# Relative attention with one head per row group: mixed product groups, six banks ahead of the first slot, 288 of 384 columns stored

## Chip, cores and metric

One Trainium2 chip, one of its NeuronCores. The metric is the device time of one execution in microseconds (us), median over runs. All data is float32.

## What is computed

Four blocks over x, [8, 256, 128]; each adds an attention and a feed-forward part to x. The change lies in the attention of the last block, relative attention with 16 heads of 8 channels:

```python
q, k, v = heads(xn @ Wq), heads(xn @ Wk), heads(xn @ Wv)
r = (rel_pos_emb[idx] @ Wr).reshape(2 * L - 1, NUM_HEADS, DEPTH).transpose(1, 0, 2)
AC = jnp.einsum('bhld,bhmd->bhlm', q + u_bias[None, :, None, :], k)
BD = jnp.einsum('bhld,hrd->bhlr', q + v_bias[None, :, None, :], r)
score = (AC + _rel_shift(BD)) / jnp.sqrt(jnp.float32(DEPTH))
attn = jax.nn.softmax(score, axis=-1)
out = jnp.einsum('bhlm,bhmd->bhld', attn, v)
return out.transpose(0, 2, 1, 3).reshape(B, L, D_MODEL) @ Wo + bo
```

`_rel_shift` takes from row l of BD (511 columns) the 256 columns that begin at 255 - l.

## The kernel before

The program runs its stages one after the other. The second to last is `wide_attention(core, False)`. Its work is cut into 64 **units**, eight for each of eight sequences (a sequence is called a batch here): a unit is one half t of the queries (128 rows) and four heads. Heads have 8 channels, padded to 32 partitions, so four heads share the 128 partitions: one head in each **row group** of 32 rows of TensorE's array. Matmuls in different row groups can run side by side. Before, a unit takes two of the four row groups (`rows`) and two head quadruples (`hqs`).

A unit goes through these steps:
- `relative` (TensorE, L1604): four table products, [128 queries x 384 columns] each, one PSUM bank each. ACT (L1776, three of the four) and DVE (L1933, the fourth) copy them to the SBUF tile `raw`.
- `store` (L1740) writes `raw` to DRAM on SP's queue, `fetch` (L1749) reads it back skewed into `rel`; this is the shift.
- `score` (L1623): four score matmuls into two PSUM banks. `add_relative` (DVE): one addition of `rel` over 1024 columns (L1882), then the maximum of each row (L1885); GpSimd subtracts it (L1842).
- `turn_probs` (L1632): eight transposes, four to a bank, in two banks; ACT takes the exponential (L1771, `exps`).
- `weigh` (L1648): eight matmuls with the values, each into 32 PSUM partitions, that is one **column group** of the array.

All engines run the same loop over **slots** n, in the order of the code. Slot n does the scores of unit n, the transposes of unit n-2 (XL), the weighing of unit n-3 (WL) and the table products of unit n+6 (AHEAD). Slots -7 to -1 are a prologue, with table products alone. Once per batch come **side tasks** at the end of a slot: q (L1574, evicted by DVE L1872 and L1874), k (L1582, ACT), v (L1593, ACT), and twice `turn_back` (L1658, then DVE's `normal`, L1903 and L1907), once per half `turn_out` (L1664, ACT), and `project_out` (L1670, DVE's `residual` L1914). Table products and side tasks share two PSUM banks in turn: a task waits until the task two before it has been evicted (`bank_free`). TensorE and the others execute strictly in the order written, so a wait holds back all that follows on that engine.

Of the kernel before, what the change touches and what calls it, by code (L numbers as in the profile page):

```python
# [16 lines left out]
ACT = mybir.ActivationFunctionType  # L17
AX = mybir.AxisListType

P = 128  # L20
BATCH, LEN, DIM = 8, 256, 128
TOK = BATCH * LEN
BANK = 512
# [22 lines left out]
class Stage:  # L46
# [20 lines left out]
    def sem(self, name):  # L67
        if name not in self.sems:
            self.sems[name] = self.ctx.enter_context(self.nc.semaphore(f"{self.tag}_{name}"))
        return self.sems[name]  # L70
# [16 lines left out]
def cols(i, width, size=None):  # L87

    return bass.ds(i * width, size or width)

def over(ap, *dims):

    return bass.AP(ap.tensor, ap.offset, [list(ap.ap[0])] + [list(d) for d in dims])
# [1367 lines left out]
    st.clear()  # L1462

def wide_attention(core, causal):

    nc, psum = core.nc, core.psum
    H, DH, ROW = 16, 8, 32
    scale = 1.0 / float(np.sqrt(DH))
    src = core.xn if causal else core.h  # L1470
    SCORES, SIDE, TURN, WEIGHED, BACK = 0, 2, 4, 6, 7
    AHEAD, RAW, REL, W3 = 6, 3, 8, 384
    BF16 = mybir.dt.bfloat16

    units = []
# [7 lines left out]
    N, PER = len(units), len(units) // BATCH  # L1483
    last_of = {(b, t): max(n for n, u in enumerate(units) if u[:2] == (b, t)) for b in range(BATCH) for t in range(2)}
    FIRST = -4 if causal else -AHEAD - 1
    XL, WL = 2, 3

    side = {n: [] for n in range(FIRST, N + 8)}
# [15 lines left out]
    order = [task for n in range(FIRST, N + 8) for task in side[n]]  # L1504

    def side_bank(task):
        return SIDE + order.index(task) % 2

    with Stage(core) as st:
        sem = st.sem  # L1510

        def freed(task):
            kind, i, j = task
            if kind == "r":
                return (sem("raw_act"), 3 * i + j + 1) if j < 3 else (sem("raw_dve"), i + 1)
            if kind == "q" or kind == "k" and not causal:
                return sem(kind + "_kept"), 2 * i + j + 1
            if kind == "turn":
                return sem("oT"), 2 * i + j + 1
            return sem({"lat": "lat", "k": "k_kept", "v": "v_kept", "out": "done"}[kind]), i + 1  # L1520

        qu = st.sb("qu", [P, 2, 4, LEN])
        kS = st.sb("kS", [P, 2, 1 if causal else 4, LEN])
        vp = st.sb("vp", [P, 2, 2, 1 if causal else H, ROW])
        sp = st.sb("sp", [P, 3, 2, BANK])
        prT = st.sb("prT", [P, 2, 8, P])
        mx = st.sb("mx", [P, 3, 8])
        oA = st.sb("oA", [P, 2, BANK])
        inv = st.sb("inv", [P, 2, H])
        o = st.sb("o", [P, 2, P])  # L1530
        oT = st.sb("oT", [P, 2, LEN])
        KD = P // 2 if causal else P
        wq = st.sb("wq", [KD, H, ROW])
        wk = st.sb("wk", [KD, 4 if causal else H, ROW])
        if causal:
            w = core.c["l2_w"]
# [3 lines left out]
        else:  # L1540
            w = core.c["l3_w"]
            wr = st.sb("wr", [P, H, ROW])
            rS = st.sb("rS", [P, 4, BANK])
            qv = st.sb("qv", [P, 2, 4, LEN])
            bias = st.sb("bias", [P, 4, 2])
            raw = st.sb("raw", [P, RAW, 4, W3])
            rel = st.sb("rel", [P, REL, 2, BANK])
# [175 lines left out]
        def sync(sp_):  # L1723
            if causal:
                return
            sp_.wait_ge(sem("bias_zero"), 1)
            spread = core.dram["l3_cols"].rearrange("(q r d) c -> r d q c", q=4, r=4)
            for r in range(4):
                sp_.dma_start(bias[ROW * r:ROW * r + DH, :, :], spread[r, :, :, 0:2]).then_inc(sem("bias"), 16)

            def row(u):
                b, t = units[u][:2]
                return core.rel_d[2 * b + t:2 * b + t + 1, :], u % 4

            def store(u):
                row_u, k = row(u)
                sp_.wait_ge(sem("raw_act"), 3 * u + 3)
                sp_.wait_ge(sem("raw_dve"), u + 1)
                dst = row_u.rearrange("a (p n) -> (a p) n", p=P)
                sp_.dma_start(dst[:, 4 * k * W3:4 * (k + 1) * W3],  # L1740
                              raw[:, u % RAW, :, :].rearrange("p h n -> p (h n)")).then_inc(sem(f"stored{u % RAW}"), 16)

            def fetch(u):
                row_u, k = row(u)
                sp_.wait_ge(sem(f"stored{u % RAW}"), 16 * (u // RAW + 1))
                if u >= REL:
                    sp_.wait_ge(sem("added"), u - REL + 1)
                skew = row_u[:, P - 1:P - 1 + P * (core.rel_pitch - 1)].rearrange("a (p n) -> (a p) n", p=P)
                sp_.dma_start(rel[:, u % REL, :, :].rearrange("p e (c n) -> p (e c) n", c=2),  # L1749
                              skew[:, 4 * k * W3:4 * (k + 1) * W3].rearrange("p (h n) -> p h n", h=4)[:, :, 0:LEN]  # L1750
                              ).then_inc(sem(f"rel{u % REL}"), 16)

            for u in range(N + 1):
                if u < N:
                    store(u)
                if u >= 1:
                    fetch(u - 1)

        def keep_raw(engine, u, j):
            engine.wait_ge(sem("product"), 4 * u + j + 1)  # L1760
            if u >= RAW:
                engine.wait_ge(sem(f"stored{u % RAW}"), 16 * (u // RAW))
            c, e = divmod(j, 2)
            return raw[:, u % RAW, 2 * e + c, :], psum[:, side_bank(("r", u, j)), 0:W3]
# [68 lines left out]
        def gpsimd(pool):  # L1833
            pool.memset(vp[:, :, :, :, :], 0.0).then_inc(sem("v_zero"), 1)
            pool.wait_ge(sem("v_zero"), 1)
            pool.memset(vp[:, :, :, :, DH:DH + 1], 1.0).then_inc(sem("v_ones"), 1)
            if causal:
                return
            for n in range(N):
                pool.wait_ge(sem("max"), n + 1)  # L1840
                at = sp[:, n % 3, :, :].rearrange("p e (c k) -> p (e c) k", c=2)
                pool.tensor_tensor(at, at, over(mx[:, n % 3, 0:4], [1, 4], [0, LEN]), ALU.subtract  # L1842
                                   ).then_inc(sem("centred"), 1)
# [313 lines left out]
```

## Time and profile before

| | |
|---|---|
| runs shown | 4092.51 us median of 3 (4085.04 to 4098.07) |
| profiled execution | 4100.97 us, span 4099.2 us |
| TensorE, busy share of the span | 86% |
| VectorE (DVE) | 57% |
| ScalarE (ACT) | 43% |
| GpSimd (POOL) | 37% |
| the stage that changes | about 3471 to 3882 us, a tenth of the span |

Busy shares of the whole span say which engine is loaded on average; what a stage waits for is read from that stage's own rows. In a timeline row stand start, duration, engine, line, operation, output <- inputs, shapes, count, and in brackets the idle time ahead of it. PE is TensorE. A float32 matmul shows as two records, a transpose as one.

### The profile page before, as it was taken

To read this page: it belongs to the slowest core of one execution; us is meant where nothing else is said; L and a number is where in the kernel's file an instruction comes from. 1 tells how busy PE (TensorE), PEld (TensorE's weight loads), DVE (VectorE), ACT (ScalarE), POOL (GpSimd) and SP (SyncE) were. 2 spreads that over 40 slices of the span, in tenths; PEclk is the share of its full clock that TensorE was granted. 3 is DMA by queue.
4 is the path that set the end of the run, shared out by engine and by line. 5 is a ranking of instruction groups with operands and counts; after the bars stand their busy time and mean duration, and the time that the engine had idled before them with its cause. 6 is when DMAs were issued, how large, how long until landed. Compare 5 with 4: busy or idle time off the path is not lost. (4 is left out here: it accounts for less than half of the span.)

```text
span 4099.2 us, 101798 instructions
## 1 busy us (share of the span) xinstructions
PE 3545.1 (86%) x41208; PEld 2121.7 (52%) x41208; DVE 2337.1 (57%) x3832; ACT 1781.6 (43%) x3420; POOL 1515.9 (37%) x2566
## 2 busy tenths in 40 slices
PE   6998767879889799789889889978988988999888
PEld 3443554535456466456546535545654554555633
DVE  4334445647445577377567657747746754455533
ACT  2223223435323366366446546636645643455412
POOL 0000004516100187177357538708726750233300
PEclk7998878989979899999999989999999998799899
DMA  1110001000000111111111011101111100676421
GB/s 59 48 48 32 0 0 31 20 26 22 15 1 1 38 34 31 34 33 32 36 31 32 24 43 32 33 31 35 33 33 32 32 22 22 222 234 216 151 71 67
DMA packets 114591, 198.81 MB, mean 48 GB/s; under 512 B 20080, under 2 KB 77744, under 8 KB 110896
## 3 DMA queue, kind: packets, MB, share of 16 engines
q1 hardware_dynamic: 111184, 190.53, 15.5%
q8 instruction: 335, 5.49, 0.6%
q10 hardware_dynamic: 2928, 1.61, 0.1%
q14 instruction: 144, 1.18, 0.1%
HBM read 89.44 MB, written 51.51 MB: 34 GB/s over the span
## 5 line engine op out<-in xcount | busy, mean ns | idle before, releaser
L1075 PE MATMUL psum<-s_wqkv,s_hT 128*128 128x512 f32 x1344 | 717.7, 623 | 105.1 <-DVE s_hT L1365 86.7
L1318 POOL TENSOR_TENSOR s_cs<-s_cs,s_sn 128x512 f32<-128x512 f32 x448 | 569.1, 1272 | 261.7 <-DVE s_sn L1393 257.0
L1346 POOL TENSOR_TENSOR s_qn<-s_cs,s_rn 128x512 f32<-128x512 f32 x448 | 458.2, 1045 | 3.8 <-PE psum L1082 1.9
L1388 DVE TENSOR_TENSOR s_cs<-psum,s_tab 128x512 f32<-128x512 f32 x448 | 306.9, 685 | 65.8 <-issue 31.8
L1237 ACT ACTIVATE s_sq<-psum 128x512 f32<-128x512 f32 x448 | 267.4, 597 | 164.2 <-PE psum L1075 162.2
L1313 POOL MEMSET s_kT<- 128x256 f32 (+1 forms) x8 | 2.9, 365 | 875.4 <-POOLq L84 875.4
L1075 PEld LDWEIGHTS psum<-s_wqkv,s_hT 128*128 128x128 f32 x1344 | 215.8, 198 | 183.7 <-DVE s_hT L1365 93.7
L1393 DVE TENSOR_TENSOR s_sn<-psum,s_tab 128x512 f32<-128x512 f32 x448 | 305.3, 681 | 0.0
L1398 DVE TENSOR_REDUCE s_ss<-s_sq 128x8 f32<-128x512 f32 x448 | 303.2, 677 | 0.0
L1114 PE MATMUL psum<-s_kT,s_qT 64*32 64x64 f32 (+1 forms) x13312 | 227.0, 233 | 86.5 <-issue 79.0
L1272 ACT ACTIVATE s_va<-psum 64x256 f32<-64x256 f32 x768 | 288.7, 376 | 14.6 <-PE psum L1075 8.0
L1406 DVE TENSOR_REDUCE s_mx<-psum 128x8 f32<-128x512 f32 (+1 forms) x224 | 172.0, 768 | 204.1 <-PE psum L1114 204.1
L273 POOL MEMSET s_ones<- 128x128 f32 x13 | 2.7, 204 | 757.6 <-POOLq L84 757.6
L579 DVE TENSOR_TENSOR s_hid<-s_sg,psum 128x512 f32<-128x512 f32 x168 | 115.6, 688 | 285.7 <-PE psum L530 285.7
L1153 PE MATMUL psum<-s_oT,s_wo 128*128 128x256 f32 x896 | 232.7, 405 | 24.9 <-ACT s_oT L1283 24.9
L553 ACT ACTIVATE s_sg<-psum 128x512 f32<-128x512 f32 x168 | 100.3, 597 | 334.4 <-PE psum L525 334.3
L1243 ACT ACTIVATE s_prT<-psum 128x512 f32<-128x512 f32 x256 | 152.3, 595 | 209.6 <-PE psum L1096 209.3
L1283 ACT ACTIVATE s_oT<-psum 128x512 f32<-128x512 f32 x224 | 133.9, 598 | 239.3 <-PE psum L1146 239.3
L1114 PEld LDWEIGHTS psum<-s_kT,s_qT 64*32 64x32 f32 (+1 forms) x13312 | 178.2, 108 | 104.3 <-issue 89.5
L1153 PEld LDWEIGHTS psum<-s_oT,s_wo 128*128 128x128 f32 x896 | 169.7, 199 | 111.0 <-issue 90.5
L1842 POOL TENSOR_TENSOR s_sp<-s_sp,s_mx 128x1024 f32<-128x1024 f32 x64 | 121.1, 1893 | 279.1 <-DVE s_mx L1885 279.1
L1258 ACT ACTIVATE s_kT<-psum 128x512 f32<-128x512 f32 x224 | 134.1, 599 | 189.8 <-PE psum L1089 189.8
(340 smaller groups left out, 7324.8 us busy)
## 6 DMA issues: line engine op xcount, KB each, us to landing
rel_d<-s_raw SPq DMA_DIRECT2D x64, 768.0 KB, 4.0
s_vb<-s_va SPq DMA_DIRECT2D x576, 65.0 KB, 2.0
s_rel<-rel_d SPq DMA_DIRECT2D x64, 512.0 KB, 5.1
s_cb<-comb_d SPq DMA_DIRECT2D x18, 1024.0 KB, 6.3
s_wqkv<-in_l_wqkv SPq DMA_DIRECT2D x7, 1536.0 KB, 6.7
s_vb<-s_va SPq DMA_DIRECT2D x48, 130.0 KB, 2.3
s_vb<-s_va SPq DMA_DIRECT2D x192, 32.5 KB, 1.8
s_wo<-in_l_wo SPq DMA_DIRECT2D x7, 512.0 KB, 6.8
```

Source lines behind the costliest of these rows:

```text
L1075: pe.matmul(psum[:, bank, :], hT[:, b % 2, cols(t, P)], wqkv[:, cols(kind * G + g, BANK)], start=True, stop=True).then_inc(sem(name), 1)
L1114: mm = pe.matmul(psum[W * w:W * w + W, SCORES + e, cols(j, KW)], qT[rows, u % 2, j, cols(w, W)], kT[rows, (u // 2) % 2, j, t * P + W * w:t ...
L1153: mm = pe.matmul(psum[:, V, 0:LEN], wo[:, 4 * g + i, :], oT[:, j % 2, i, :], start=(i == 0), stop=(i == 3))
L1237: act.activation(sq[:, kind, :], psum[:, (Q, K)[kind], :], ACT.Square).then_inc(sem(name), 1)
L1243: act.activation(prT[:, u % 2, cols(i, BANK)], psum[:, TURN, :], ACT.Exp, scale=8.0).then_inc(sem("probs"), 1)
L1272: last = act.activation(va[DH * e:DH * e + DH, r, :].rearrange("p (c j d) -> p c j d", c=2, j=4)[:, c, :, 0:DH], psum[DH * c:DH * c + DH, ...
L1318: pool.tensor_tensor(cs[:, kind, u % 3, :], cs[:, kind, u % 3, :], sn[:, kind, u % 2, :], ALU.add).then_inc(sem(name), 1)
L1346: pool.tensor_tensor(qn[:, kind, u % 2, :].rearrange("p (h d) -> p h d", h=8), cs[:, kind, u % 3, :].rearrange("p (h d) -> p h d", h=8), o ...
L1388: dve.tensor_tensor(cs[:, kind, u % 3, :].rearrange("p (h d) -> p h d", h=8), x, over(tab[:, t, 2 * kind, :], [0, 8], [1, DH]), ALU.mult)
L1393: dve.tensor_tensor(y.rearrange("p h (f d) -> p h f d", f=2), swapped, over(tab[:, t, 2 * kind + 1, :], [0, 8], [hd, 2], [1, hd]), ALU.mul ...
L1398: dve.tensor_reduce(ss[:, (u // 2) % 2, u % 2, 8 * kind:8 * kind + 8], sq[:, kind, :].rearrange("p (h d) -> p h d", h=8), AX.X, ALU.add).t ...
L1406: dve.tensor_reduce(mx[:, u % 2, :].rearrange("p (j e) -> p j e", e=2), bank_scores(), AX.X, ALU.max).then_inc(sem("max"), 1)
```

## The change

`wide_attention` with `causal` false now calls a new function, `relative_attention`, written out for this case; the causal use is untouched. What differs from the code before:

- A unit is (b, t, hq): one head in each of the four row groups (was: two heads in each of two row groups).
- Scores go to four banks instead of two. The transposes have one bank instead of two. The bank of `turn_back` is now one of the two side banks.
- A slot is written as: two scores and two table products in four distinct row groups, four transposes, the other two scores and two products, four transposes, then eight weighing matmuls whose outputs go round the four column groups (before: round two).
- DVE adds in two halves of 512 columns, each on its own two banks; `top` (the maximum) comes at the end of DVE's slot, behind `normal` and `query`; the copy of a product to `raw` comes first. For the first five units DVE copies two of four products.
- AHEAD is 5 (was 6). Tasks ahead of slot 0 go round six banks. q is made in two slots, one half each.
- `store` issues four DMAs, one for each 32 rows of queries, of 288 columns per head (the columns that the skewed read touches), instead of one DMA of 384.

```diff
+    SCORES, SIDE, TURN, WEIGHED = 0, 4, 6, 7
+    AHEAD, RAW, REL, W3 = 5, 3, 8, 384
+    units = [(b, t, hq) for b in range(BATCH) for t in range(2) for hq in range(4)]
+    RAW_ORDER = (2, 3, 0, 1)
...
+        side[b * PER - AHEAD - 2] += [("q", b, 0)]
+        side[b * PER - AHEAD - 1] += [("q", b, 1)]
...
+    banks = [i % 6 if i < EARLY else SIDE + i % 2 for i in range(len(order))]
...
+    def on_vector(u):
+        return (1, 3) if u < AHEAD else (1,)
...
+                row = ROW * RAW_ORDER[j]
+                pe.matmul(psum[:, side_bank(("r", u, j)), 0:W3], qv[row:row + ROW, b % 2, hq, cols(t, P)],
+                          rS[row:row + ROW, hq, P - P * t:P - P * t + W3], start=True,
+                          stop=True).then_inc(sem("product"), 1)
...
+                for e in range(2):
+                    if s_on:
+                        mm = score(n, c, e)
+                    if r_on:
+                        relative(u, 2 * c + e)
...
+                for s in range(2):
+                    for r in range(4):
+                        c, e = divmod(r, 2)
+                        mm = pe.matmul(psum[ROW * r:ROW * r + ROW, WEIGHED, cols(hq, P)], vp[:, b % 2, s, 4 * hq + r, :],
+                                       prT[:, n % 2, 4 * e + 2 * c + s, :], start=(s == 0), stop=(s == 1),
+                                       skip_group_check=True)
...
+                products(n, u, 0)
+                if 0 <= n - XL < N:
+                    turn_probs(n - XL, 0)
+                products(n, u, 1)
+                if 0 <= n - XL < N:
+                    turn_probs(n - XL, 1)
+                if 0 <= n - WL < N:
+                    weigh(n - WL)
...
+                for i in range(4):
+                    rows, span = cols(i, ROW), bass.ds(P - ROW - ROW * i, LEN + ROW)
+                    sp_.dma_start(dst[rows, 4 * k:4 * k + 4, span], raw[rows, u % RAW, :, span]
+                                  ).then_inc(sem(f"stored{u % RAW}"), 16)
...
+                for i in on_vector(u) if 0 <= u < N else ():
+                    dst, at = keep_raw(dve, u, i)
+                    dve.tensor_copy(dst, at).then_inc(sem("raw_dve"), 1)
+                if 0 <= n < N:
+                    add_relative(n, 0)
+                    add_relative(n, 1)
...
+                for kind, b, j in side[n]:
+                    if kind == "q":
+                        query(b, j)
+                if 0 <= n < N:
+                    top(n)
...
 def wide_attention(core, causal):
+
+    if not causal:
+        return relative_attention(core)
```

TensorE's order in one slot of the middle of the stage, before, from the slot's scores to the side task (here q):

```order
L1623 MATMUL psum<-s_kS,s_qu 128x256
L1604 MATMUL psum<-s_rS,s_qv 128x384
L1623 MATMUL psum<-s_kS,s_qu 128x256
L1604 MATMUL psum<-s_rS,s_qv 128x384
L1623 MATMUL psum<-s_kS,s_qu 128x256 x2
L1632 MATMUL psum<-c_ident,s_sp 128x128 x4
L1604 MATMUL psum<-s_rS,s_qv 128x384 x2
L1632 MATMUL psum<-c_ident,s_sp 128x128 x4
L1648 MATMUL psum<-s_prT,s_vp 32x128 x8
L1574 MATMUL psum<-stream_h,s_wq 128x256 x4
```

And the same place in the changed kernel (L1599 is `score`, L1581 `relative`, L1619 the transposes, L1632 `weigh`, L1557 q):

```order
L1599 MATMUL psum<-s_kS,s_qu 128x256
L1581 MATMUL psum<-s_rS,s_qv 128x384
L1599 MATMUL psum<-s_kS,s_qu 128x256
L1581 MATMUL psum<-s_rS,s_qv 128x384
L1619 MATMUL psum<-c_ident,s_sp 128x128 x4
L1599 MATMUL psum<-s_kS,s_qu 128x256
L1581 MATMUL psum<-s_rS,s_qv 128x384
L1599 MATMUL psum<-s_kS,s_qu 128x256
L1581 MATMUL psum<-s_rS,s_qv 128x384
L1619 MATMUL psum<-c_ident,s_sp 128x128 x4
L1632 MATMUL psum<-s_prT,s_vp 32x128 x8
L1557 MATMUL psum<-stream_h,s_wq 128x256 x2
```

The last two products, which stood alone between the transposes, now stand with the last two scores; q comes in halves, the other half a slot later.

DVE's order around q, before:

```order
L1882 TENSOR_TENSOR s_sp<-psum,s_rel 128x1024
L1885 TENSOR_REDUCE s_mx<-s_sp 128x4
L1933 COPY s_raw<-psum 128x384
L1872 TENSOR_TENSOR s_qv<-psum,s_bias 128x512
L1874 TENSOR_TENSOR s_qu<-psum,s_bias 128x512
L1872 TENSOR_TENSOR s_qv<-psum,s_bias 128x512
L1874 TENSOR_TENSOR s_qu<-psum,s_bias 128x512
```

and in the changed kernel (L1857 is the copy to `raw`, L1825 the additions, L1814 and L1816 q, L1830 `top`):

```order
L1857 COPY s_raw<-psum 128x384
L1825 TENSOR_TENSOR s_sp<-psum,s_rel 128x2x256 x2
L1814 TENSOR_TENSOR s_qv<-psum,s_bias 128x512
L1816 TENSOR_TENSOR s_qu<-psum,s_bias 128x512
L1830 TENSOR_REDUCE s_mx<-s_sp 128x4
L1857 COPY s_raw<-psum 128x384
L1825 TENSOR_TENSOR s_sp<-psum,s_rel 128x2x256 x2
L1814 TENSOR_TENSOR s_qv<-psum,s_bias 128x512
L1816 TENSOR_TENSOR s_qu<-psum,s_bias 128x512
L1830 TENSOR_REDUCE s_mx<-s_sp 128x4
```

The maximum of a slot, and the copy of the next slot behind it, now stand behind the eviction of q (and, in other slots, behind `normal`).

## Rows read from the trace of the kernel before

**Rows 1.** Windows: the prologue, one batch, another batch (PE, PEld, DVE, ACT, POOL busy, clock, DMA, GB/s)
```profile
3470.00:3514.00 44.00, 36.80 (x89) 18.45 (x89) 10.67 (x22) 11.37 (x23) 2.01 (x2) 0.66 0.43 144
...
3615.90:3660.99 45.09, 43.32 (x354) 26.43 (x353) 27.33 (x34) 24.24 (x47) 15.14 (x8) 1.00 0.72 234
...
3709.01:3757.16 48.15, 46.15 (x354) 27.76 (x353) 27.44 (x34) 24.30 (x47) 15.14 (x8) 0.93 0.68 219
```

**Rows 2.** Timeline of PE: pieces of slots at full clock
```profile
3576.94 0.48 PE L1623 MATMUL psum<-s_kS,s_qu 32*128 32x256 f32 x1
...
3578.01 0.66 PE L1632 MATMUL psum<-c_ident,s_sp 128*128 128x128 f32 x4
...
3848.80 0.97 PE L1604 MATMUL psum<-s_rS,s_qv 32*128 32x384 f32 x4
3849.70 0.66 PE L1632 MATMUL psum<-c_ident,s_sp 128*128 128x128 f32 x4
3850.28 1.07 PE L1648 MATMUL psum<-s_prT,s_vp 128*32 128x128 f32 x16
3851.28 1.13 PE L1623 MATMUL psum<-s_kS,s_qu 32*128 32x256 f32 x8
```

**Rows 3.** Timeline, all engines: q at the end of a slot
```profile
3707.09 1.59 PEld L1574 LDWEIGHTS psum<-stream_h,s_wq 128*128 128x128 f32 x8 [0.20 <-issue]
...
3709.01 0.69 PE L1623 MATMUL psum<-s_kS,s_qu 32*128 32x256 f32 x2
3709.47 0.68 DVE L1872 TENSOR_TENSOR s_qv<-psum,s_bias 128x512 f32<-128x512 f32 x1
3710.06 0.68 DVE L1874 TENSOR_TENSOR s_qu<-psum,s_bias 128x512 f32<-128x512 f32 x1
...
3710.89 0.56 PE L1604 MATMUL psum<-s_rS,s_qv 32*128 32x384 f32 x1 [1.18 <-DVE s_qu L1874]
```

**Rows 4.** Timeline, all engines: a slot behind `turn_back`
```profile
3696.78 0.66 PE L1658 MATMUL psum<-c_ident,s_oA 128*128 128x128 f32 x4
...
3698.58 0.58 PE L1604 MATMUL psum<-s_rS,s_qv 32*128 32x384 f32 x1 [0.30 <-DVE s_raw L1933]
```

**Rows 5.** Groups by line: count | busy us, mean ns | idle before
```profile
L1882 DVE TENSOR_TENSOR s_sp<-psum,s_rel 128x1024 f32<-128x1024 f32 x64 | 78.4, 1225 | 115.4 <-PE psum L1623 115.4
L1885 DVE TENSOR_REDUCE s_mx<-s_sp 128x4 f32<-128x1024 f32 x64 | 78.1, 1220 | 2.2
...
L1933 DVE COPY s_raw<-psum 128x384 f32<-128x384 f32 x64 | 35.2, 549 | 27.1 <-PE psum L1604 27.0
```

**Rows 6.** Page, part 5: narrow matmuls of the local attention, columns as above
```profile
L1114 PE MATMUL psum<-s_kT,s_qT 64*32 64x64 f32 (+1 forms) x13312 | 227.0, 233 | 86.5 <-issue 79.0
```

**Rows 7.** Timeline of PE: pieces of a slot at the low clock
```profile
3664.52 1.83 PE L1604 MATMUL psum<-s_rS,s_qv 32*128 32x384 f32 x4
3666.28 1.11 PE L1632 MATMUL psum<-c_ident,s_sp 128*128 128x128 f32 x4
3667.32 1.92 PE L1648 MATMUL psum<-s_prT,s_vp 128*32 128x128 f32 x16
```

**Rows 8.** Timeline, all engines: first table product, first score, first addition
```profile
3482.63 0.91 PE L1604 MATMUL psum<-s_rS,s_qv 32*128 32x384 f32 x4 [1.81 <-DVE s_qu L1874]
...
3510.83 0.63 PE L1623 MATMUL psum<-s_kS,s_qu 32*128 32x256 f32 x1
...
3514.21 1.23 DVE L1882 TENSOR_TENSOR s_sp<-psum,s_rel 128x1024 f32<-128x1024 f32 x1 [1.79 <-PE psum L1623]
```

**Rows 9.** Page, part 6: DMA issues, KB each, median us to landing
```profile
rel_d<-s_raw SPq DMA_DIRECT2D x64, 768.0 KB, 4.0
...
s_rel<-rel_d SPq DMA_DIRECT2D x64, 512.0 KB, 5.1
```

**Rows 10.** DMA of SP's queue, 3600 to 3800 us: packets, MB, share of 16 engines
```profile
q1 hardware_dynamic: 22842, 44.53, 68.6%
```

**Rows 11.** The same, 2500 to 2600 us (local attention, copies from 32 partitions)
```profile
q1 hardware_dynamic: 2496, 3.07, 12.7%
```

326 lines of the change are left out of this document (added).

## The prediction

> **What bounds the kernel now.** First the windows, to see which engine is full in the stage that changes. In one batch of eight slots (45.09 us) TensorE is busy 43.32 us, DVE 27.33, ACT 24.24, GpSimd 15.14 [rows 1]: the stage is TensorE's, and it must be read from TensorE's own order. So next the timeline of TensorE. A slot at the full clock is a fixed sequence [rows 2]: the mixed part (four scores, two products) from 3576.94 to 3578.01, 1.07 us; four transposes 0.59; the two lone products 3848.80 to 3849.70, 0.90; four transposes 3849.70 to 3850.28, 0.58; weighing 3850.28 to 3851.28, 1.00. Together 4.14. Eight of them are 33.1 of a batch's 45.1 us; the rest is side tasks and waits.
>
> The timeline shows what those are. q takes 3707.09 to 3709.01, 1.92 us. The next slot's scores start, and its first product then waits until 3710.89 for DVE's last addition to q [rows 3], 1.88 lost. Behind `turn_back` (0.59) the second product of the next slot starts at 3698.58, 1.80 after the turn began, against 0.59 otherwise: it waits for a bank that DVE copies only after `normal` [rows 4]. In the same way I read from the starts of the parts, over a batch: side tasks q 1.92, k 1.82, v 0.64, `turn_back` 2 x 0.59, `turn_out` 2 x 0.26, `project_out` 0.54, together 6.6; waits for q 1.9, behind the two `turn_back` 2 x 0.98, behind `turn_out` 2 x 0.2, k 0.5, v 0.3, together 5.1. 33.1 + 6.6 + 5.1 = 44.8, against 45.09 measured [rows 1]. The reading holds.
>
> Two more things. Some batches take 48.15 us, at a mean clock of 0.93 [rows 1]: a stretch of 6.8 us at the lower level (1.2 GHz), where transposes take 1.04 for 0.59 and the two products 1.76 for 0.90 [rows 7]. It costs 3.06; four of the batches have it. And the prologue, from the first product to the first score, lasts 3482.63 to 3510.83, 28.2 us, for 24 products [rows 8], at a clock of 0.66 [rows 1]: two banks, so every pair waits for its copies.
>
> **The change part by part.** *The mixed parts.* Scores of one head and products of another go to four distinct row groups. Row groups run side by side: in the mixed part 4 scores and 2 products take 1.07, and its length is that of one row group's own work, two scores (a lone product pair needs 0.90, one product's own length 0.85 and 0.05 of stagger [rows 2]). After, each row group has either one product or one score per part, so a part lasts as long as a product: 0.85, taken from the pair; the lower bound is the same, since a product's 384 columns do not shrink. Two parts 1.70, before 1.97.
>
> *Weighing.* Outputs go round four column groups instead of two. With two, 16 records take 1.00 [rows 2], of which about 0.87 is the two groups' eight records in turn and 0.13 start and end. With four I take 0.44 + 0.13 = 0.57. The bounds: 1.00 if two at a time stays the limit, 0.57. I take 0.57, because the local attention's matmuls of 64 rows x 32 columns, spread over all column groups, take 227.0/13312 = 17 ns each [rows 6]. A record of 128 columns here takes 0.109, so one of 64 would take 54 ns by itself: at least three run at once there.
>
> So a slot is 2 x 0.85 + 2 x 0.59 + 0.57 = 3.45: 0.69 less, 5.5 per batch.
>
> *The single transpose bank* waits for an exponential of 0.6 us between the two groups of transposes; the second mixed part (0.85) lies there. No cost, except in the last slots, which have no products: about 0.1 per slot and 0.7 per slot of the drain, +1.5 in all with the drain's weighing shorter.
>
> *Waits in a slot.* A product's bank is free again 0.85 + 0.55 copy [rows 5] + about 0.1 after its start, 1.5; the second part starts 1.44 after the first. +0.05 a slot. DVE: copy 0.55, two half additions (half of 1.225 each, with a start of their own, 0.69), maximum 1.22 [rows 5]: 3.1 of 3.5. But it is nearly a ring: second scores, addition, maximum, copy, second products. 1.0 until the scores are there, then 0.7 + 1.15 + 0.6 = 3.45 to 3.5. DVE has no slack left, so whatever is put between addition and maximum delays TensorE in full.
>
> *And that is where `query` and `normal` now stand.* q halves: the four additions before ended 3.80 after q began, and were 0.59 apart [rows 3]; two fewer gives 2.6. The half's matmuls are 0.96. The next slot's second product (bank, first half) or first product (q itself, second half) waits 2.6 - 0.96 = 1.6; the maximum and the copy behind it add 0.1. Twice: 3.4 per batch, before 1.9. Behind `turn_back` the side bank is free 1.3 after the turn's start (1.80 less the copy [rows 4]), then maximum and copy hold the second part until 3.0: 0.98 lost, as before, twice. Behind `turn_out`, k and v the same bank waits as before, but they are no longer covered by the second pair of scores: 0.43 x 2, 0.75, 0.54, in all 2.15, before 1.2. Waits per batch: 3.4 + 1.96 + 2.15 + 0.3 = 7.8, before 5.1.
>
> A batch is 8 x 3.45 + 6.6 + 7.8 = 42.0, less 0.2 where a wait covers another: 41.8. That is 3.3 less than 45.1; the slots' gain of 5.5 is given back by 2.2 through DVE. From slot 4 to slot 58 there are 6.75 batches: **-22**.
>
> *Prologue.* Five units in place of six, four row groups, six banks. The clock stays low: per unit 1.7 (the pair's 1.76 [rows 7]), 8.5, then k 3.8 and v 0.7 at that clock: 13. The ring of three `raw` buffers gives a second bound: unit 3 is copied once unit 0 is stored, 2.8 + four issues of 0.34 + 4.0 landing [rows 9] = 8.1, and unit 4 follows by 11. `rel` of unit 0 lands at 8.1 + 5.1 [rows 9] = 13.4; the first addition comes 3.4 behind the first score [rows 8]. So the first score is at 13 (12 to 16) instead of 28.2: **-15**. Slots 0 to 3, 27 us now, are a little shorter, -2 (0 to -5). One unit's products move behind the prologue, slot 58: **+1**. The drain **+1.5** less 1.
>
> Sum: -22 - 15 - 2 + 1 + 0.5 = -37.5, say -38. It is made against the profiled execution, 4100.97, which becomes 4063; the median of the runs is 4092.51, so the forecast for it is 4092.5 - 38 = **4055**. A difference of about 0.3%, 12 us, is what a measurement of this kernel can tell from none.
>
> *Stores.* 590 KB instead of 786 KB per unit, but in pieces of 1152 bytes from 32 partitions each. SP issues five DMAs per slot, 1.8 us of 5.2. Now a batch moves its data with 0.73 of the DMA engines' time [rows 1]; 0.686 x 16 x 200 us for 44.53 MB is 49 us of engine time per MB [rows 10]. The local attention's copies, also from 32 partitions, cost 0.127 x 16 x 100 / 3.07 = 66 [rows 11]. With 1.11 MB per unit that is 3.4 to 4.6 us of 16 engines in a slot of 5.2: hidden. A unit is fetched four slots ahead of its use, 20 us, and needs about 11.
>
> **The rivals.** *DMA becomes the bound.* A store's engines may get in each other's way, since all read from 32 partitions at once; if stores cost twice the 49, a unit takes (2 x 0.59 + 0.52) x 49 / 16 = 5.2 us, the whole slot, and fetches come late in the slots that are shorter. I put half of the steady gain on it: 4077. For it: [rows 11] is a third dearer than [rows 10]. Against: that row is still well below double. 
>
> *Weighing stays two at a time.* +0.43 x 64 = 27: 4082 less some DVE waits that it covers, 4078. Against it [rows 6], though in other shapes. 0.11.
>
> *DVE is the bound in every slot.* If each half addition costs 0.8 instead of 0.69, the ring is 3.7 and every slot pays 0.2: +13, 4068. 0.12.
>
> *Slower: the clock.* What decides is how often TensorE falls to 1.2 GHz. Now it does so four times in the stage, each time in the slots with the idle 1.18 behind q [rows 3], and pays 3.06. After, there are two such waits per batch, each a little shorter (about 0.8 and 1.1 idle), and the weighing between them is brief. The gain is gone when twelve more stretches of 6.8 us are low; with twenty more, half of the stage, it is 4092 - 38 + 61 = 4115. Against: the wait of 1.18 did it in four of seven batches only, the waits behind `turn_back` never, and the shorter ones fill less of a slot. 0.08.
>
> **How the numbers follow.** Forecast with its own range 4037 to 4068: 0.59, rivals 0.10, 0.11, 0.12, 0.08. Faster by over 0.3% (below 4080): the forecast, the DVE ring, most of weighing, half of DMA: 0.82. Within 0.3%: 0.09. Slower: 0.09. Range 4036 (no low stretch in the stage, -12, and a prologue of 11) to 4083, which leaves out the clock case and part of DMA.
>
> **What would show it.** In the profile after: products and scores of one part starting within 0.05 us, parts 0.85 long; 16 weighing records in 0.57; first score 13 us behind the first product; two waits of TensorE for q per batch (DVE `qu`), each above 1 us; DVE idle mostly 0 ahead of `top`; stores landing in 4 to 5 us; batches of 42 us, 45 where the clock dips. I am wrong if TensorE waits for `rel`, if weighing takes 1.0, if batches stay at 45 at the full clock, or if the clock in the stage falls below 0.85.

## The result and the profile after

The changed kernel takes 4071.14 us, the median of 8 runs (4054.79 to 4083.74); before, 4098.25 beside it (8 runs, 4085.04 to 4109.48). The ratio is 0.9932, interval 0.991 to 0.9955: **faster by 27 us**, 0.7%. The forecast was 4055 with a range of 4036 to 4083.

The profiled execution is the fastest of the eight: 4054.79 us, span 4053.0, against 4100.97 before. So its own difference of 46 us flatters the change. From the page, part 1 and part 6:

```profile
PE 3498.8 (86%) x41208; PEld 2080.9 (51%) x41208; DVE 2344.2 (58%) x3901; ACT 1771.1 (44%) x3415; POOL 1516.6 (37%) x2566
...
rel_d<-s_raw SPq DMA_DIRECT2D x256, 144.0 KB, 2.6
s_rel<-rel_d SPq DMA_DIRECT2D x64, 512.0 KB, 4.6
```

The windows of the kernel after, one batch and then the whole stage, from the first table product to the first matmul of what follows (columns as in [rows 1]):

```profile
3537.93:3580.00 42.07, 40.68 (x353) 22.80 (x352) 27.98 (x41) 22.87 (x47) 15.14 (x8) 1.00 0.82 214
...
3474.71:3835.45 360.74, 342.52 (x2809) 192.34 (x2809) 224.58 (x329) 183.35 (x372) 121.14 (x64) 0.93 0.74 199
```

and the same stage of the kernel before:

```profile
3482.63:3882.50 399.87, 382.76 (x2808) 231.60 (x2809) 217.27 (x260) 194.42 (x377) 121.12 (x64) 0.90 0.65 211
```

A batch at the full clock went from 45.09 [rows 1] to 42.07 us. The forecast said 41.8. The stage is 39 us shorter, and it begins 7.9 us earlier, which is work ahead of it that the change does not touch. That much is scatter: in the twelve profiles of the whole program shown below the stage begins anywhere from 3467.4 to 3490.1 us. It is one reason why the medians differ by less than the profiles; the other is the clock inside the stage (`again`, below).

The timeline of TensorE after, in one batch, first behind q's first half, then behind its second half and in the slots that follow (a "mixed part" is four scores and products together; a slot has two):

```profile
3537.94 0.69 PE L1599 MATMUL psum<-s_kS,s_qu 32*128 32x256 f32 x3
...
3539.38 0.91 PE L1581 MATMUL psum<-s_rS,s_qv 32*128 32x384 f32 x2 [0.54 <-DVE s_qu L1816]
3540.22 0.66 PE L1619 MATMUL psum<-c_ident,s_sp 128*128 128x128 f32 x4
...
3585.04 1.13 PE L1557 MATMUL psum<-stream_h,s_wq 128*128 128x256 f32 x4
3586.10 0.69 PE L1599 MATMUL psum<-s_kS,s_qu 32*128 32x256 f32 x2
3587.64 0.56 PE L1581 MATMUL psum<-s_rS,s_qv 32*128 32x384 f32 x1 [0.85 <-DVE s_qu L1816]
...
3588.50 0.66 PE L1619 MATMUL psum<-c_ident,s_sp 128*128 128x128 f32 x4
3589.08 0.48 PE L1599 MATMUL psum<-s_kS,s_qu 32*128 32x256 f32 x1
...
3590.10 0.66 PE L1619 MATMUL psum<-c_ident,s_sp 128*128 128x128 f32 x4
3590.68 0.64 PE L1632 MATMUL psum<-s_prT,s_vp 128*32 128x128 f32 x16
3591.26 0.66 PE L1641 MATMUL psum<-c_ident,s_oA 128*128 128x128 f32 x4
3591.84 0.48 PE L1599 MATMUL psum<-s_kS,s_qu 32*128 32x256 f32 x1
...
3593.43 0.66 PE L1619 MATMUL psum<-c_ident,s_sp 128*128 128x128 f32 x4
```

Weighing runs from 3590.68 to 3591.26, 0.58 where [rows 2] has 1.00. The mixed part behind q's second half takes 3586.10 to 3588.50, 2.40 us. One without a wait takes 0.86; no slot of this kernel has one, it is read from the batch of `best` below, from the slot behind v. So 1.54 is lost behind q's second half, 1.43 behind its first half (about 3537.93 to 3540.22), and 0.73 behind `turn_back` (3591.84 to 3593.43). The second mixed part of a slot takes 3589.08 to 3590.10, 1.02; over a batch it takes 0.97 to 1.01 in every slot.

The timeline of all engines at the beginning of the stage, answering to [rows 8]:

```profile
3474.71 4.49 PE L1581 MATMUL psum<-s_rS,s_qv 32*128 32x384 f32 x24 [1.81 <-DVE s_qu L1816]
...
3476.78 4.19 SPq L1702 DMA_DIRECT2D rel_d<-s_raw  x8
...
3486.40 0.48 PE L1599 MATMUL psum<-s_kS,s_qu 32*128 32x256 f32 x1 [0.79 <-DVE s_raw L1857]
...
3488.21 0.56 DVE L1857 COPY s_raw<-psum 128x384 f32<-128x384 f32 x1 [1.86 <-DMA rel_d<-s_raw]
3488.69 0.68 DVE L1825 TENSOR_TENSOR s_sp<-psum,s_rel 128x512 f32<-128x512 f32 x1
```

First score 11.7 us behind the first product (28.2 before), first addition 14.0 (31.6 before). Eight issues of store DMAs take 4.19 us of SP, 0.52 each.

### The profile page after: what moved, and what is told of

Its sections match the earlier page's. It is cut to its first block and busy times, and to the rows that moved or that the text cites. A ratio compares the mean times of both kernels' runs of the same rounds, so it can differ in the third digit from the quotient of the medians.

```text
span 4053.0 us, 102058 instructions
## 1 busy us (share of the span) xinstructions
PE 3498.8 (86%) x41208; PEld 2080.9 (51%) x41208; DVE 2344.2 (58%) x3901; ACT 1771.1 (44%) x3415; POOL 1516.6 (37%) x2566
```

## The experiments

All kernels but `last_before` differ from the changed kernel by the edit shown. "Batch" is the length of a batch at the full clock; "low" is an estimate of what the stage loses to the lower clock, each window's time multiplied by one minus its granted clock (it counts waits inside a low stretch as well); "stage less low" is the rest. Ratios are to the kernel before, run on the same chip.

| kernel | us (range) | ratio | batch | stage | low | stage less low |
|---|---|---|---|---|---|---|
| before | 4098.25 (4085.04 to 4109.48) | 1 | 45.09 | 399.9 | 38.9 | 361.0 |
| after | 4071.14 (4054.79 to 4083.74) | 0.9932 [0.991, 0.9955] | 42.07 | 360.7 | 26.2 | 334.5 |
| again | 4065.16 (4038.23 to 4074.92) | 0.9903 [0.9874, 0.9933] | 42.07 | 371.3 | 36.6 | 334.7 |
| weigh_two | 4054.96 (4048.76 to 4078.23) | 0.9905 [0.988, 0.9929] | 42.10 | 366.2 | 31.5 | 334.7 |
| store_one | 4053.48 (4042.87 to 4071.06) | 0.989 [0.9866, 0.9914] | 42.07 | 367.1 | 36.2 | 330.9 |
| prologue_two | 4072.86 (4066.45 to 4079.07) | 0.9932 [0.9913, 0.9952] | 42.08 | 377.4 | 37.2 | 340.2 |
| weigh_half | 4082.98, one run | | 45.46 | 375.1 | 11.1 | 364.0 |
| weigh_half_again | 4073.8 (4061.17 to 4084.82) | 0.9939 [0.9917, 0.9961] | 45.46 | 376.4 | 11.1 | 365.3 |
| top_first | 4063.71 (4058.62 to 4076.37) | 0.992 [0.9902, 0.9939] | 42.00 | 363.3 | 30.1 | 333.2 |
| side_first | 4032.42 (4020.5 to 4046.82) | 0.9845 [0.9822, 0.9867] | 39.23 | 333.7 | 14.3 | 319.4 |
| side_top | 4041.35 (4027.34 to 4053.28) | 0.9868 [0.9847, 0.9889] | 40.91 | 339.6 | 10.4 | 329.2 |
| best | 4019.69 (4012.43 to 4034.88) | 0.9814 [0.9786, 0.9842] | 37.64 | 319.8 | 10.2 | 309.6 |

### again: the changed kernel once more

No edit. 

> The changed kernel once more, unchanged. Theory A: the stage is shorter by about 39 us in any execution, as in the first profile (first table product to the start of the experts: 399.9 us before, 360.7 after), and what differs from run to run is the clock elsewhere: the second profile shows 359 to 365 us again, and the ratio over more rounds moves from 0.993 towards 0.991. Rival B: the stage itself varies with the clock and was lucky in the first profile: 365 to 375 us here, ratio 0.993 to 0.994.

Ratio 0.9903, and stage less low within 0.2 us of the first profile. But the stage itself took 371.3 instead of 360.7: the same instructions met other clocks. So the stage came out as rival B had it, though the ratio came nearer to A's. Windows of `again`: the stage, a batch, and the batch with the longest low stretch.

```profile
3481.40:3852.70 371.30, 352.55 (x2808) 198.01 (x2809) 224.75 (x329) 183.86 (x372) 121.14 (x64) 0.90 0.72 193
...
3620.60:3665.80 45.20, 43.81 (x356) 24.52 (x352) 27.98 (x42) 23.11 (x48) 15.14 (x8) 0.92 0.74 198
...
3709.40:3761.50 52.10, 50.71 (x359) 28.10 (x353) 28.22 (x42) 23.39 (x48) 15.14 (x8) 0.77 0.64 172
```

So one batch of one kernel takes 42.07, 45.20 or 52.10 by the clock alone. Two single profiles cannot be compared by their stage; "stage less low" and the full-clock batch can. Cut finer, the last of these batches shows where the clock falls:

```profile
3720.00:3724.00 4.00, 4.00 (x40) 2.32 (x37) 1.85 (x3) 2.45 (x5) 1.86 (x1) 1.00 0.93 275
3724.00:3728.00 4.00, 3.46 (x23) 1.57 (x21) 3.47 (x5) 1.08 (x2) 0.97 (x1) 1.00 0.95 270
3728.00:3732.00 4.00, 4.00 (x28) 2.49 (x24) 0.70 (x2) 2.07 (x5) 0.92 (x1) 0.57 0.48 127
```

The window from 3724 holds a wait for q (PE busy 3.46 of 4.00); behind it the granted clock is 0.57, which is mostly the lower level.

### weigh_two: the order of the weighing matmuls

```diff
-                for s in range(2):
-                    for r in range(4):
-                        c, e = divmod(r, 2)
+                for c in range(2):
+                    for s, e in ((0, 0), (0, 1), (1, 0), (1, 1)):
+                        r = 2 * c + e
```

> The eight weighing matmuls go round two column groups and then the other two, as far as they stand next to each other, all else as changed. Column groups run side by side: weighing 0.57 -> about 1.0 us, a batch 42.1 -> 45.5, the stage +27 us, so 0.4 us per slot, and little of it hidden. Rival (DVE's ring is the true bound): the weighing is hidden behind DVE in the slots that wait, stage +10 us or less.

Timeline of TensorE:

```profile
3568.32 0.66 PE L1632 MATMUL psum<-s_prT,s_vp 128*32 128x128 f32 x16
```

Weighing takes 0.59, as in the changed kernel, and a batch 42.10. That the four groups are asked for two at a time in the program's order changes nothing: a batch of 45.5 was expected and did not come. The next edit brings it.

### weigh_half and weigh_half_again: two column groups

The same loop as above, and the outputs go to two column groups at a time, in two halves of columns; heads thereby land in other places of the output.

```diff
+                        g = 2 * (hq // 2) + r % 2
-                        mm = pe.matmul(psum[ROW * r:ROW * r + ROW, WEIGHED, cols(hq, P)], vp[:, b % 2, s, 4 * hq + r, :],
+                        mm = pe.matmul(psum[ROW * g:ROW * g + ROW, WEIGHED, cols(2 * (hq % 2) + r // 2, P)], vp[:, b % 2, s, 4 * hq + r, :],
```

> The outputs of a unit's eight weighing matmuls go to two column groups of PSUM instead of four (which two alternates with hq), so that the heads of the output are permuted: the result is not the reference's. Theory: column groups, not the order of the instructions, let the weighing matmuls run side by side: the 16 records take 1.0 us instead of 0.57, a batch at the full clock 42.07 -> 45.3. Rival (what sets the length is the number of records, or loading of weights): 0.6 us, as in the run with the order changed alone.

Timeline and windows of `weigh_half`:

```profile
3589.53 1.07 PE L1633 MATMUL psum<-s_prT,s_vp 128*32 128x128 f32 x16
```
```profile
3539.90:3585.36 45.46, 44.07 (x354) 26.22 (x353) 28.04 (x42) 22.93 (x47) 15.16 (x8) 1.00 0.74 197
```

Weighing is back at 1.00, and every batch pays 3.4 for it: 45.46, longer than before the change. Yet the stage, 375.1, was only some 4 to 14 us longer than in the two profiles of the changed kernel, because all six later batches took 45.46 with no low stretch. Low is 11.1, against 26.2 and 36.6. One profile could be chance; here is the same kernel with eight timed runs.

> The kernel of weigh_half once more, timed. It weighs in two column groups, so a batch at the full clock takes 3.4 us more (45.46 against 42.07), 23 us over the stage. Theory: the longer weighing keeps TensorE's clock up behind the waits for q: again no low stretch in the six batches, low-clock loss in the stage about 11 us against 26 to 37 of the changed kernel, so the whole is slower than the changed kernel by only 5 to 12 us. Rival (the lack of low stretches was chance): some batches take over 47 us, and the whole is 23 us slower.

Again all six batches are 45.46 or 45.47 and low is 11.1. The median is 4073.8 against 4071.14 and 4065.16. The slower weighing is 27 us more of TensorE's work (0.42 in each of 64 slots), and the stage less low is 29 to 31 us longer; the medians are 3 to 9 us longer, and the intervals of the ratios overlap. In the profiles low is 15 to 25 us more with four column groups (26.2, 36.6, 31.5 and 30.1 in `after`, `again`, `weigh_two` and `top_first`, all with a batch of 42.0 to 42.1) than with two. So half or more of what the faster weighing saves is paid back in low-clock stretches.

### store_one: one store DMA of 384 columns

```diff
-                for i in range(4):
-                    rows, span = cols(i, ROW), bass.ds(P - ROW - ROW * i, LEN + ROW)
-                    sp_.dma_start(dst[rows, 4 * k:4 * k + 4, span], raw[rows, u % RAW, :, span]
+                sp_.dma_start(dst[:, 4 * k:4 * k + 4, :], raw[:, u % RAW, :, :]
```

> Stores as one DMA of 384 columns again, all else as changed. Theory: stores are hidden in both forms; stage within 2 us, except the prologue, where the store stands on the path of the raw ring (one issue instead of four, but more bytes): -2 to +3 us. Rival (ports of 32 partitions bind): the kernel becomes faster by 5 us or more, and landings fall below 4.0 us.

DMA of SP's queue from 3530 to 3800 us (packets, MB, share of 16 engines), first after, then `store_one`:

```profile
q1 hardware_dynamic: 54931, 55.44, 77.8%
```
```profile
q1 hardware_dynamic: 32332, 63.39, 71.8%
```

The stores of 288 columns move fewer bytes and take *more* engine time: 0.778 x 16 x 270 / 55.44 = 60.6 us per MB, against 48.9 here and 49 in [rows 10]. The packets of these two windows tell the kinds apart: a store's packet of 1152 bytes takes 71.3 ns on average, 61.9 us per MB, where the large store has 49.4; and the fetches' packets of 1024 bytes become dearer with it, 59.2 ns against 49.0, though the fetch is the same. The batch is 42.07 in both, so nobody waits for it in the steady part. Stage less low is 3.6 us shorter with one store, and the first addition comes 13.2 behind the first product, 14.0 after. The median is 12 to 18 us below those of the changed kernel, but `weigh_two`, whose stores are the changed kernel's, is as low. The ratio's interval overlaps those of both runs of the changed kernel: whether one store is faster stays open.

### prologue_two: two banks ahead of slot 0, and one copy on DVE

```diff
-    banks = [i % 6 if i < EARLY else SIDE + i % 2 for i in range(len(order))]
+    banks = [i % 2 if i < EARLY else SIDE + i % 2 for i in range(len(order))]
...
-        return (1, 3) if u < AHEAD else (1,)
+        return (1,)
```

> Tasks ahead of slot 0 in two banks, and DVE copying one of four products there, all else as changed. Theory: the prologue lasts 4.5 us per unit again, first product to first score about 22 us instead of about 11: +9 to +12 us, all in the prologue. Rival (the gain of the prologue comes from AHEAD 5 and the mixed row groups alone): +0 to +4 us.

The timeline of TensorE has the first product and the first score at

```profile
3482.85 0.91 PE L1581 MATMUL psum<-s_rS,s_qv 32*128 32x384 f32 x4 [1.81 <-DVE s_qu L1816]
...
3507.43 0.79 PE L1599 MATMUL psum<-s_kS,s_qu 32*128 32x256 f32 x1 [0.58 <-ACT s_raw L1738]
```

24.6 apart, 12.9 more than with six banks. The steady batches are unchanged (42.08). Stage less low rises by 5.7 only, because 5.9 of the 12.9 is low clock ahead of the first score (9.3 here, 3.4 in `after`). The stage as a whole is 6 to 17 us longer than in the two profiles of the changed kernel. In the median, 1.7 to 7.7 us are left, less than the 9 to 12 expected, and the intervals overlap. The run changes the banks and DVE's second copy together, so it doesn't tell their shares.

### top_first: the maximum ahead of `normal` and `query`

```diff
                     add_relative(n, 1)
+                    top(n)
...
                     if kind == "q":
                         query(b, j)
-                if 0 <= n < N:
-                    top(n)
```

> DVE takes the maximum of a slot ahead of normal and query, all else as changed. The prediction says that the slots' gain is given back because these stand between addition and maximum. If that is the cause, each q slot becomes about 1.2 us shorter and each slot behind the turn 0.3: a batch 42.1 -> 39.0. Rival: TensorE waits for the eviction itself (bank and q), which does not start earlier, since q's matmuls end later than the maximum would: 41.6 to 42.1 per batch, no change of the whole.

```profile
3578.70:3620.70 42.00, 40.62 (x357) 22.71 (x352) 28.45 (x42) 22.85 (x48) 15.15 (x8) 1.00 0.81 214
```

42.00 against 42.07: no effect. The place of the maximum in DVE's order is not what holds TensorE. DVE's own waits in a batch of `after` (us in total, times, longest) say why. Ahead of `query` (s_qv) and of `normal` (s_inv) it stands idle until the side task's matmuls are done, 1.6 and 1.2 us each time, and the maximum of 1.2 fits in there.

```profile
DVE s_qv L1814 <- PE psum L1557: 3.3, 2, 1.6
...
DVE s_inv L1836 <- PE psum L1641: 2.3, 2, 1.2
```

### side_first and side_top: the side task ahead of the weighing

```diff
-                if 0 <= n - WL < N:
-                    weigh(n - WL)
                 for task in side[n]:
...
+                if 0 <= n - WL < N:
+                    weigh(n - WL)
```

The side task goes ahead of the weighing, so 0.57 us of TensorE's work stands between it and the next slot; DVE's and ACT's orders are unchanged. `side_top` has this and the edit of `top_first`.

> TensorE does the side task of a slot ahead of the weighing instead of behind it, all else as changed. If the waits are for evictions of side tasks, the weighing (0.57) now covers that much of each: q slots -0.45 each, behind the turn back -0.37, behind turn_out -0.42, v -0.5, k -0.57: a batch 42.1 -> 38.5, the stage -24 us. Rival (DVE's ring of addition, maximum and copy binds in all slots): a batch stays above 41.

> Both of the two edits above together. If evictions are what TensorE waits for, it equals side_first within 0.5 us per batch, or is slightly below, because the copy no longer waits for the maximum; if the place of the maximum matters more once the weighing covers part of the wait, a batch comes to 37.5.

Windows of one batch, `side_first`, then `side_top`:

```profile
3569.60:3608.83 39.23, 38.49 (x354) 22.16 (x353) 27.95 (x42) 22.54 (x48) 15.16 (x8) 1.00 0.84 229
```
```profile
3559.90:3600.81 40.91, 39.83 (x354) 22.35 (x352) 28.23 (x42) 22.55 (x48) 15.14 (x8) 1.00 0.83 220
```

Two lines moved give 2.84 us per batch, nearly as much as the whole change did (3.02), and no batch of the six has a low stretch: low is 14.3. The ratio is 0.9845. The batch was expected at 38.5. The parts that came out otherwise are k, which now waits for `residual` (2.41 us where it took 1.82), and the mixed part behind v (1.90, was 1.38). The waits of TensorE for q in a batch (PE and PEld, its weight loads, see the same waits), after and then `side_first`, with DVE's two waits from above:

```profile
PE psum L1581 <- DVE s_qu L1816: 1.4, 2, 0.8
...
PEld psum L1581 <- DVE s_qu L1816: 1.1, 1, 1.1
```
```profile
DVE s_qv L1814 <- PE psum L1557: 2.0, 2, 1.0
...
DVE s_inv L1836 <- PE psum L1641: 1.0, 2, 0.5
...
PEld psum L1581 <- DVE s_qu L1816: 0.6, 1, 0.6
...
PE psum L1581 <- DVE s_qu L1816: 0.3, 1, 0.3
```

In `side_top` the maximum ahead of `normal` and `query` costs 1.68 per batch, which neither of the two expectations had. DVE's idle time ahead of the evictions is now 1.0 (q) and 0.5 (`turn_back`), so a maximum of 1.2 makes them late by 0.2 and 0.7; the mixed parts became longer by 0.18 twice and 0.66 twice, together 1.68. So the maximum behind the side tasks' evictions costs nothing in the changed kernel and is needed as soon as the weighing is moved.

### best: two more side tasks moved

To `side_first` two edits are added: ACT evicts v ahead of its eviction of the weighed outputs, and DVE does `residual` in the slot of `project_out`, ahead of the maximum, instead of at the start of the next slot.

```diff
+                for task in side[n]:
+                    if task[0] == "v":
+                        keep_value(task)
...
-                for kind, b, j in side[n - 1] if n > FIRST else []:
-                    if kind == "out":
-                        residual(b)
...
+                    elif kind == "out":
+                        residual(b)
```

> side_first, and two evictions moved: ACT evicts v ahead of the accumulated outputs, and DVE adds the projected output to x in the slot of project_out instead of the next. In side_first the slot behind v pays 0.9 us and k in its slot 0.6. Theory: both go, a batch 39.23 -> 37.9, the stage -9 us. Rival (DVE's ring takes up what is freed): 39.0 or more.

```profile
3529.50:3567.14 37.64, 37.37 (x354) 21.97 (x352) 27.95 (x42) 22.65 (x48) 15.14 (x8) 1.00 0.87 245
```

The expectation was 37.9. The two parts named above are what went: k takes 1.82 again, and the mixed part behind v 0.86. TensorE is busy 37.37 of 37.64 us, all six later batches take 37.63 to 37.65, and the kernel 4019.69 us: 0.9814 of before, 45 to 51 us below the two medians of the changed kernel. The slot behind q's second half in the timeline of `best`:

```profile
3548.42 0.65 PE L1632 MATMUL psum<-s_prT,s_vp 128*32 128x128 f32 x16
3548.99 0.69 PE L1599 MATMUL psum<-s_kS,s_qu 32*128 32x256 f32 x2
3549.96 0.56 PE L1581 MATMUL psum<-s_rS,s_qv 32*128 32x384 f32 x1 [0.28 <-DVE s_qu L1820]
```

### last_before and last_after: the last block alone

The first three blocks are left out, so that the 3.4 ms ahead of the stage, whose length differs by 23 us among the profiles, are gone.

```diff
-    program(nc, dram, out)
+    program(nc, dram, out, start=3)
```

> The kernel before with the last of the four blocks alone (the first three are left out, so the result is not the reference's). Theory: what is left varies less from run to run, and the clock ahead of the stage no longer matters; about 640 us. The stage (first table product to the experts) 395 to 400 us.

> The changed kernel with the last block alone, as last_before. Theory: the difference to last_before is that of the stage: 26 us from work at the full clock, and -2 to +12 us from fewer or shorter low stretches, in all 28 to 38 us. Rival (part of the gain was upstream scatter): below 25 us.

669.97 us (667.81 to 677.65, 7 runs) and 635.65 (625.16 to 644.74, 6 runs): **34.3 us less**. The two ranges are far apart, but the second is wide: one run took 625.16, the other five 634.79 to 644.74. The kernel before was expected at about 640, which was 30 too low; its stage and the difference came as expected. Windows of the stage in `last_before`, then in `last_after`:

```profile
63.00:460.30 397.30, 381.08 (x2808) 231.00 (x2809) 217.16 (x260) 194.38 (x377) 121.12 (x64) 0.91 0.65 212
```
```profile
63.30:421.20 357.90, 337.91 (x2809) 189.96 (x2809) 224.57 (x329) 183.27 (x372) 121.15 (x64) 0.94 0.74 201
```

Low is 35.5 and 22.3, so 26 us of the stage's 39 are work and waits at the full clock and 13 the clock's. The profile of `last_before` is its slowest run, 677.65, so the 13 may be high.

## Why the prediction was right, and where it was not

**The sum.** Forecast: -38. Measured by the whole kernel -27 and, with `again`, -34; by the last block alone -34.3. The forecast's own range of 4037 to 4068 is -55 to -24 as a difference, and all three lie in it. The median of 4071.14 itself does not, though it is inside the full range of 4036 to 4083: the forecast was counted from 4092.51, the median of three runs of the kernel before, and its median over eight is 6 us higher.

By pieces of the stage (a batch counts from the first score of its first slot; in brackets the part of each that is low):

| piece | forecast | before | after | again |
|---|---|---|---|---|
| prologue | -15 | 28.2 (11.8) | 11.7 (3.4) | 11.6 (3.4) |
| first batch | -3.6 | 48.3 (12.1) | 41.9 (6.8) | 44.1 (8.5) |
| six batches | -19.8 | 282.4 (13.6) | 261.8 (10.2) | 271.8 (22.1) |
| last batch and drain | +0.7 | 41.0 (1.4) | 45.4 (5.7) | 43.8 (2.5) |

The forecast's terms are laid on these pieces here: slots 0 to 3 and half a batch in the second row, a quarter of a batch, slot 58 and the drain in the last. The last row was the worst: +4.4 and +2.9 where +0.7 was forecast. In the drain of `after` TensorE idles three times ahead of transposes, where it did not before: twice 0.78 us for ACT's copy out of the one bank that they now have (foreseen at 0.7) and once 1.09 for GpSimd. Around these waits the granted clock falls to the lower level, at 3824 us, and it stays there to the end of the stage; this was not foreseen.

**The parts of a slot.** Weighing was put at 0.57 from [rows 6] and is 0.58; `weigh_half`, beside `weigh_two` with the same order, shows that the column groups make the difference to 1.00. Additions of half the size take 687 ns (0.69 foreseen):

```profile
L1825 DVE TENSOR_TENSOR s_sp<-psum,s_rel 128x512 f32<-128x512 f32 x128 | 87.8, 687 | 24.0 <-PE psum L1599 24.0
```

A mixed part without a wait takes 0.86 (0.85 foreseen). The rivals *weighing stays two at a time* and *DVE is the bound* fall: a batch at the full clock would be 45.5 by the first (as `weigh_half` has it) and 43.4 by the second.

**The waits.** Their sum is near, 7.5 us in a batch where 7.8 was forecast, and that is in part luck, because errors of both signs cancel. Too high were the waits behind q (1.7 each; 1.43 and 1.54) and behind `turn_back` (0.98 each; 0.73), 0.9 together. Too low was the wait inside a slot: 0.3 per batch, but each of the eight second mixed parts takes 0.97 to 1.01 for 0.86, 1.0 together. The trace does not name what the second product there waits for. q in two halves also costs 2.12 us of TensorE where 1.92 was kept. The batch of 42.07 is 0.3 above the forecast. Of the signs that the prediction named, parts of 0.85 and waits for q above 1 us each did not show (TensorE's idle time there is 0.54 and 0.85; the rest of what is lost lies in the parts around it).

**The step that failed is the cause of the waits**: "DVE has no slack left, so whatever is put between addition and maximum delays TensorE in full". `top_first` took `query` and `normal` out from between them and the batch stayed at 42.00, because DVE does have slack just there: it idles 1.6 us ahead of `query` and 1.2 ahead of `normal`, until the side task's matmuls are done. What the runs show in its place: TensorE waits for the *eviction of the side task itself*, because this order puts the side task last in a slot, and the mixed part, which needs the evicted bank or q, directly behind it. Putting the weighing between the two (`side_first`) gave 2.84 per batch; evicting v and `project_out` earlier (`best`) another 1.59. Together 4.4 of the 7.8 us of waits per batch that I had added up as given. I had found where each wait was and what ended it, and then looked for its cause one step too far down DVE's list.

**The prologue.** First score at 11.7 (13 foreseen, 12 to 16), first addition at 14.0 (16.4 by the forecast's own terms). `prologue_two` puts it back to 24.6, so the six banks, with DVE's second copy, are the cause. "The clock stays low" did not hold: low in it is 3.4 us, and in the five profiles where the clock was at its full level up to the first score (`weigh_two`, `weigh_half_again`, `top_first`, `best`, `last_after`) that score came at 9.5 to 9.8. The third `raw` buffer binds only in slot 0: the copy of unit 5 waits 1.86 for a store.

**The stores.** Issues were taken as 0.34 and follow each other by 0.52 in a series of four; landing was taken as 4 to 5 and is 2.6 (4.2 in the prologue). Engine time is 60.6 us per MB of the queue: a quarter dearer, less than [rows 11] had hinted (66), and not double. The trace with four of them in a row does not bear out a factor of two: it shows 61.9/49.4 = 1.25 for the stores' own packets and 60.6/49 = 1.24 over all bytes of the queue, and no wait of DVE for `rel` in a batch. The rival *DMA becomes the bound* falls.

**The clock.** The term that was mis-sized. I took the low stretches as they were before. Low in the stage is 38.9 and 35.5 before; 26.2, 36.6 and 22.3 after: some 2 to 13 less. The table shows where: prologue and first batch have 12 to 14 less (23.9 before; 10.2 and 11.9 after), which I had counted as the prologue's gain or not at all; the last batch has 1 to 4 more; and in the six steady batches it varies from one execution to the next, 10.2 and 22.1 in these two profiles and 15 to 20 in `weigh_two`, `store_one`, `prologue_two` and `top_first`, with 13.6 before. The rival *slower: the clock* had the size wrong, and of its mechanism the runs show a part: with the short weighing all six of these profiles have low stretches among the six steady batches, with the long one (`weigh_half`) not one of twelve batches has, and that is worth, with the last batch, 15 to 25 us of the stage, against the 61 of that rival. But over the kernel before the steady batches did not clearly get more of it.

**What stays open.** In `after` and `again` fourteen low stretches begin in the six steady batches, each 1.5 to 2.6 us after the end of one of the two waits for q: nine behind the first half's idle 0.54, five behind the second half's 0.85 (the windows of `again` above show one). The records do not show why the same sequence leads to a low stretch in one batch and not in the next. And `store_one` is not separated from the changed kernel.

**Slips in the forecast's arithmetic**, none of which decides anything here: half of the steady gain would put the DMA rival at 4066, and its 4077 is the whole of it; -12 and a prologue of 11 give 4041 for the lower end, not 4036; 8.1 + 5.1 is 13.2.

## To carry to other kernels

When a loop's heavy part gets faster, count again the small tasks that share a bank with it: for each, name the eviction that frees the bank and see that TensorE has independent work between the task and the next user; moving two lines here was worth nearly as much per batch as the change (2.84 us against 3.02). A saving on the busy engine that leaves its waits standing may be paid back by the clock: `weigh_half` with 27 us more work ended 3 to 9 us behind, while `side_first`, which took waits away, gained from both. And where the scatter of the whole program is as large as the effect, compare the loop at one clock level, or cut the program down to the stage.

## What the runs showed of the hardware

- **Column groups run side by side also when they are not asked for in turn.** 16 records over four column groups took 0.57 to 0.59 in either order (`after`, `weigh_two`), over two 1.00 (`before`, `weigh_half`). The gain is in how many groups are in use, not in the order.
- **The low stretches went with the waits, not only with the load.** Batches in which TensorE waited little (37.64, 39.23) or worked longer between the same waits (45.46) had no low stretch in the six later batches of each profile (`best`, `side_first`, and `weigh_half` in both of its profiles); those of 42.07 became 43.6, 45.2, up to 47.6 in other runs, and once 52.
- **A DMA of fewer bytes can cost more.** Four DMAs of 144 KB took 2.1 us of SP's time and 61.9 us of engine time per MB in their packets; one of 768 KB took 0.32 in most cases (up to 0.82 in the prologue) and 49.4.
